# Second expert matmul in three fp32r passes, with split tiles from GpSimd and VectorE

## The chip, the cores and the metric

The kernel runs on one core of a Trainium2 chip. The metric is the device time in microseconds of one launch, the median of several runs. TensorE is PE here, VectorE DVE, ScalarE ACT, GpSimd POOL, and SP is the engine that issues most DMAs.

## The reference, cut to what matters

Two layers, each `x = x + attention(layernorm(x)) + experts(layernorm(x))`, on x of 4 batches by 512 tokens by 128. The change touches the experts of the second layer alone, four recursions over four dense experts:

```python
for r in range(R):                        # R = 4, E = 4, F = 512, H = 128
    flat = cur.reshape(-1, h)
    logits = flat @ Wg[r] + bg[r]
    vals, idx = jax.lax.top_k(logits, TOPK)
    w = jax.nn.softmax(vals, axis=-1)
    cw = jnp.sum(jax.nn.one_hot(idx, E, dtype=flat.dtype) * w[..., None], axis=1)
    hmid = jax.nn.gelu(jnp.einsum('nh,ehf->enf', flat, W1) + b1[:, None, :])
    y = jnp.einsum('enf,efh->enh', hmid, W2) + b2[:, None, :]
    out = jnp.einsum('ne,enh->nh', cw, y)
    cur = cur + out.reshape(b, s, h)
```

Beside it the second layer has a softmax attention with 16 heads of width 8.

## The kernel before, in words

The first layer takes the first 550 us and is not touched. The second runs in 16 rounds, R = 4 i + r: batch i (of four, 512 tokens each), recursion r. A round holds the expert recursion r of batch i, and the attention of four heads (the r-th quarter) of the same batch. Every engine has its own hand-written order of instructions, and semaphores (`ROUND[...]`) tie the orders together. An engine takes its instructions strictly in that order.

PE's order of a round is at the end of `round_` in the tensor block, below. Its pieces: `scores(t)` (t = 0 to 3, 128 queries each, four heads, into the four banks of `quad`), `logits`, `hidden(n)` (n = 0 to 15: expert n // 4, 128 of its 512 hidden columns; three fp32r passes by `mm3`: high by high, low weight by high, high weight by low), `outputs(n)` (the same n, second matmul, summed over the four tiles of an expert into one bank; plain fp32, which PE runs as two passes, L1311), `turn_maxima`, `turned(t)`, `values(R, t)`, and `rows(R + 1)`, which makes queries and keys of the next round. In the first round of a batch there come also `project_v`, `turn_attention` and `attention_out`, the last two for the batch before.

A value in fp32r has fewer bits than fp32. A tile is split into a rounded copy (high) and a subtraction of the two (low); three passes over them keep the accuracy of fp32.

ACT does the gelu of each hidden tile (L530) out of banks 4 and 5, in turns, into `hd`, which has 16 tiles; `hidden(n)` waits for gelu n - 2. Then it does four exps (L545), and the rows' high parts.

DVE's order of a round: split `cur` (L877, L878), `gates` (L840 to L851), `heads` (L816 to L820), in the first round of a batch the copy of V (L886), then `smax(0)`, `weigh` (L856, L857), `smax(1)`, `smax(2)`, the result of the batch before where there is one (L827), `smax(3)`, the split of the maxima (L895 to L899), `qm` (L901), `expert(0)` to `expert(2)` (L867 scales, L873 adds to `cur`), `rows(R + 1)` (L808, L810), `expert(3)`. `smax(t)` (L861) takes the row maximum out of `quad`, and `scores(t + 1)` on PE waits for it.

POOL has nothing to do in the rounds. Before them it clears some tiles, makes W1's low part (L968) and adds a bias to `x1` (L971).

Of the kernel before, what the change touches and what calls it, by code (L numbers as in the profile page):

```python
# [69 lines left out]
def build(nc, A, out, const_d, dbg=None):  # L70
    with ExitStack() as ctx:
        def sb(name, shape, dt=F32):
            return ctx.enter_context(nc.sbuf_tensor(name, shape, dt))
# [130 lines left out]
        xH = sb("xH", [P, B * S], F32R)  # L204
        xL = sb("xL", [P, B * S], F32R)
# [31 lines left out]
        N_ROUNDS = ("xn_split", "w1_split", "w1_low", "cur_split", "rows_ready", "rows_high", "rows_taken", "v_ready", "v_taken", "scores_ready",  # L237
# [30 lines left out]
        def _(sp):  # L268
# [33 lines left out]
            sp.dma_start(W2[:, :, :, :], A["L1_ffn_W2"].rearrange("e (a q) h -> q e a h", q=P)).then_inc(w2_loaded, 16)  # L302
# [253 lines left out]
        def _(dve):  # L556
# [272 lines left out]
            def round_(R):  # L829
# [86 lines left out]
        def _(pool):  # L916
# [52 lines left out]
            pool.wait_ge(l2_loaded, 16 * N_2)  # L969
            pool.wait_ge(l2_norm_step, B)  # L970
            pool.tensor_tensor(x1[:, :, :], x1[:, :, :], boB[:, :].unsqueeze(1).broadcast_to([P, B * NT, P]), ALU.add).then_inc(l2_pool_step, 1)  # L971

        @block.tensor
        def _(pe):
# [237 lines left out]
            def rows(R):  # L1212
                i, r = divmod(R, R1)
                bs = slice(i * S, (i + 1) * S)
# [39 lines left out]
            def round_(R):  # L1254
                i, r = divmod(R, R1)
                bs = slice(i * S, (i + 1) * S)
                high, low = (xH[:, bs], xL[:, bs]) if r == 0 else (cH[:, :], cL[:, :])
# [46 lines left out]
                def outputs(n):  # L1304
# [102 lines left out]
```

## Time and profile before

| | us |
|---|---|
| median of 3 runs | 1234.76 (1231.03 to 1237.84) |
| the profiled execution | 1235.15 |
| its span | 1233.4 |
| PE busy | 1062.5 (86%) |
| DVE busy | 762.0 (62%) |
| ACT busy | 600.8 (49%) |
| POOL busy | 230.3 (19%) |
| PE clock granted, mean of the span | 0.953 |

The span runs from the first to the last instruction. The rounds take the second half of it, from 580 us on. The share that PE is busy is a mean over both layers; in the rounds it is near the whole.

### The profile page before, as it was taken

The numbers are of one execution on the slowest core, as the hardware profiler recorded it, in microseconds if no ns is written. First come the engines' busy times: TensorE is split into PE (matmuls) and PEld (weight loads), VectorE is DVE, ScalarE is ACT, GpSimd is POOL, SyncE is SP. The second block draws the span as 40 slices with busy tenths as digits, with TensorE's granted clock in tenths as the row PEclk, the third lists the DMA queues.
The fourth block names the chain that finished last, engine by engine and source line by source line (L and its number), as shares of the span: only waits on it lengthen the run. The fifth ranks groups of instructions, "written<-read, shape, count | busy, mean of one in ns | idle before, by whom it ended". The sixth has DMA issues, their size and how long they took to land.

```text
span 1233.4 us, 16163 instructions
## 1 busy us (share of the span) xinstructions
PE 1062.5 (86%) x6126; PEld 644.6 (52%) x6126; DVE 762.0 (62%) x1315; ACT 600.8 (49%) x879; POOL 230.3 (19%) x179
## 2 busy tenths in 40 slices
PE   2757877887787787893999999999999999999998
PEld 2535655656565565593455445544554455544553
DVE  5996867778686777528465445544555456544662
ACT  2233344443444343342655555555655566556653
POOL 3444535454454533004000000000000000000000
PEclk9878989898898999996999999999999999999999
DMA  7000000000000000202000001000010000011000
GB/s 199 1 0 1 1 0 0 0 0 0 0 0 0 1 1 2 69 2 68 35 35 34 1 35 43 35 1 35 35 43 1 35 35 35 3 41 35 35 35 9
DMA packets 15317, 29.02 MB, mean 24 GB/s; under 512 B 5568, under 2 KB 9428, under 8 KB 13216
## 3 DMA queue, kind: packets, MB, share of 16 engines
q1 hardware_dynamic: 12400, 27.05, 6.5%
q10 hardware_dynamic: 2864, 1.24, 0.5%
q8 instruction: 36, 0.59, 0.2%
q14 instruction: 17, 0.14, 0.0%
HBM read 27.11 MB, written 1.18 MB: 23 GB/s over the span
## 4 chain that ended last, share of the span: by engine, by line
PE 62%; DVE 21%; ACT 9%; issue 5%; POOL 2%; DMA 1%; DVEq 0%; POOLq 0%; ACTq 0%; SPq 0%
PE bank L1311 16%; PE bank L985 6%; PE bank L1228 4%; PE bank L987 4%; PE bank L986 4%; ACT ex L545 2%; PE bank L1082 2%; PE quad L1277 2%; ACT hd L530 2%; DVE arena L678 2%; PE bank L1034 2%; PE quad L1267 2%; DVE arena L727 2%; DVE sm L682 2%; DVE sm L684 2%
## 5 line engine op out<-in xcount | busy, mean ns | idle before, releaser
L1311 PE MATMUL bank<-hd,W 128*128 128x512 f32 x512 | 244.5, 605 | 0.0
L530 ACT ACTIVATE hd<-bank,b1c 128x512 f32<-128x512 f32 x256 | 176.2, 688 | 96.6 <-PE bank L987 95.6
L867 DVE SCALAR_TENSOR_TENSOR add<-bank,b2T,cwB 128x512 f32<-128x512 f32 x64 | 48.0, 751 | 201.8 <-PE bank L1311 201.8
L545 ACT ACTIVATE ex<-quad 128x2048 f32<-128x2048 f32 x64 | 120.1, 1877 | 94.1 <-PE quad L1277 94.1
L861 DVE TENSOR_REDUCE mx<-quad 128x4 f32<-128x2048 f32 x64 | 146.5, 2288 | 30.9 <-PE quad L1267 30.9
L1311 PEld LDWEIGHTS bank<-hd,W 128*128 128x128 f32 x512 | 90.6, 189 | 116.5 <-issue 97.1
L359 ACT ACTIVATE arena<-quad 128x512 f32<-128x512 f32 x128 | 72.5, 590 | 55.6 <-PE quad L987 53.5
L985 PE MATMUL bank<-cH,W1h 128*128 128x512 f32 x192 | 86.3, 449 | 5.6 <-DVE cL L878 2.7
L986 PE MATMUL bank<-cH,W1l 128*128 128x512 f32 x192 | 76.0, 396 | 0.0
L987 PE MATMUL bank<-cL,W1h 128*128 128x512 f32 x192 | 75.8, 395 | 0.0
L1228 PE MATMUL bank<-ex,Vx 128*32 128x512 f32 x512 | 68.2, 605 | 0.0
L938 POOL TENSOR_TENSOR arena<-arena,gg 128x512 f32<-128x512 f32 x32 | 43.6, 1362 | 91.1 <-DVE arena L671 91.1
L985 PEld LDWEIGHTS bank<-cH,W1h 128*128 128x128 f32 x192 | 35.9, 187 | 38.1 <-ACT hd L530 22.6
L1034 PE MATMUL quad<-Wbd,arena 128*64 128x128 f32 x576 | 53.4, 344 | 0.0
L1031 PE MATMUL quad<-Bhl,pair 128*128 128x512 f32 x36 | 23.1, 643 | 32.8 <-POOL Bhl L955 25.6
L946 POOL TENSOR_TENSOR arena<-arena,sm 128x512 f32<-128x512 f32 x32 | 37.3, 1165 | 71.3 <-DVE sm L694 71.3
L1267 PE MATMUL quad<-kx,qx 32*128 32x512 f32 x256 | 32.6, 498 | 19.0 <-DVE qx L810 12.7
L1034 PEld LDWEIGHTS quad<-Wbd,arena 128*64 128x64 f32 x576 | 42.2, 175 | 12.4 <-issue 12.4
L942 POOL TENSOR_TENSOR arena<-arena 128x512 f32<-128x512 f32 x32 | 41.0, 1282 | 33.9 <-DVE arena L678 33.9
L955 POOL TENSOR_TENSOR Bhl<-Bst,Bhl 2x512 fp32r<-2x512 f32 x32 | 39.9, 1256 | 31.3 <-ACT Bhl L368 31.3
L663 DVE TENSOR_REDUCE sm<-arena 128x8 f32<-128x512 f32 x32 | 21.8, 680 | 38.6 <-ACT arena L392 38.4
L1082 PE MATMUL bank<-arena,cst 128*34 128x512 f32 x64 | 35.9, 645 | 9.0 <-POOL arena L950 8.0
(287 smaller groups left out, 2082.9 us busy)
## 6 DMA issues: line engine op xcount, KB each, us to landing
cwB<-gate_rows SPq DMA_DIRECT2D x16, 1024.0 KB, 4.6
ex<-in_L_ffn_W SPq DMA_DIRECT2D x1, 1024.0 KB, 5.8
out<-fin SPq DMA_DIRECT2D x4, 256.0 KB, 2.3
arena<-in_L_attn_gamma ACTq DMA_DIRECT2D x1, 512.0 KB
arena<-in_L_attn_theta ACTq DMA_DIRECT2D x1, 512.0 KB
arena<-in_L_attn_wk SPq DMA_DIRECT2D x1, 512.0 KB, 10.5
arena<-in_L_attn_wv SPq DMA_DIRECT2D x1, 512.0 KB, 9.9
arena<-in_L_attn_wq SPq DMA_DIRECT2D x1, 512.0 KB, 11.5
```

What stands on the lines that cost most here:

```text
L359: act.activation(dst, bank[2 + m % 2][:, :], ACT.Copy).then_inc(CHUNK["proj_taken"], 1)
L530: act.activation(hd[:, n, :], bank[4 + n % 2][:, :], ACT.Gelu_apprx_tanh, bias=b1c[:, n:n + 1]).then_inc(ROUND["gelu_ready"], 1)
L545: act.activation(ex[:, t % 2, :, :], quad[:, :, :], ACT.Exp, scale=float(AD) ** -0.5).then_inc(ROUND["exps_ready"], 1)
L861: dve.tensor_reduce(mx[:, t, :], quad[:, :, :], AX_X, ALU.max, negate=True).then_inc(ROUND["score_max"], 1)
L985: pe.matmul(to, lh, rh, start=start, stop=False, skip_group_check=True)
L986: pe.matmul(to, ll, rh, start=False, stop=False, skip_group_check=True)
L987: return pe.matmul(to, lh, rl, start=False, stop=stop, skip_group_check=True)
L1034: last = pe.matmul(to[64 * k:64 * k + 64, a * P:(a + 1) * P], T[:, 4 * hf + a, 2 * g + k, :], Wbd[:, 2 * g + k, 4 * hf + a, :], start=Fals ...
L1082: pe.matmul(bank[6 + u % 2][0:34, :], pair_t, gw[:, u, :], start=True, stop=True)
L1228: last = pe.matmul(bank[5][32 * h:32 * h + 32, :], Vx[:, t, QH * r + h, :], ex[:, t % 2, h, :], start=(t == 0), stop=(t == NT - 1), skip_g ...
L1267: last = pe.matmul(quad[:, h, :], qx[rows_, R % 2, t * P:(t + 1) * P], kx[rows_, R % 2, :], start=True, stop=True)
L1311: last = pe.matmul(bank[4 if e % 2 else 6][:, :], W2[:, e, a, :], hd[:, n, :], start=(a == 0), stop=(a == NF - 1))
```

## The change

The second expert matmul becomes three fp32r passes by `mm3`. Its right side is a ring of 12 pairs of tiles, `hdh` (high) and `hdl` (low); tile m = 16 R + n goes to place m % 12. ACT's gelu now writes into eight fp32 tiles, four for even n, which lie in the memory of `xn`, and four for odd n. POOL makes all highs and the lows of even n, DVE the lows of odd n. Gelu m waits for the low of tile m - 8, POOL's high for the outputs of tile m - 12. The order of PE is another: `outputs(0)` to `outputs(3)` come ahead of `hidden(12)`, and of the rest fewer stand behind `rows(R + 1)`. W2 is loaded into the second half of `ex`, and split at the start like W1, by DVE and POOL. The split of the normed input (`xH`, `xL`) keeps two batches instead of four; that of batches 2 and 3 is made by POOL at the end of rounds 4 and 8. POOL's addition to `x1` comes after round 0.

```diff
-        hd = sb("hd", [P, E1 * NF, S])
-        W2 = sb("W2", [P, E1, NF, P])
+        RING = 3 * NF
+        hdl = sb("hdl", [P, RING, S], F32R)
+        hdh = sb("hdh", [P, RING, S], F32R)
+        hd = [xn[:, :, :].rearrange("p (k t) d -> p k (t d)", k=4), sb("hd", [P, 4, S])]
+        W2h = sb("W2h", [P, E1, F1], F32R)
+        W2l = sb("W2l", [P, E1, F1], F32R)
...
@@ scalar, round_
-                    if R:
-                        act.wait_ge(ROUND["outputs_ready"], E1 * (R - 1) + n // NF + 1)
-                    act.activation(hd[:, n, :], bank[4 + n % 2][:, :], ACT.Gelu_apprx_tanh, bias=b1c[:, n:n + 1]).then_inc(ROUND["gelu_ready"], 1)
+                    m = E1 * NF * R + n
+                    if m >= 8:
+                        act.wait_ge(ROUND["odd_low" if n % 2 else "even_low"], (m - 8) // 2 + 1)
+                    act.activation(hd[n % 2][:, m // 2 % 4, :], bank[4 + n % 2][:, :], ACT.Gelu_apprx_tanh, bias=b1c[:, n:n + 1]).then_inc(ROUND["gelu_ready"], 1)
@@ vector, before the rounds
-                link(dve.tensor_copy(xH[:, bs], xn2T[:, bs]))
-                dve.tensor_tensor(xL[:, bs], xn2T[:, bs], xH[:, bs], ALU.subtract).then_inc(ROUND["xn_split"], 1)
+                if b < 2:
+                    link(dve.tensor_copy(xH[:, b, :], xn2T[:, bs]))
+                    dve.tensor_tensor(xL[:, b, :], xn2T[:, bs], xH[:, b, :], ALU.subtract).then_inc(ROUND["xn_split"], 1)
...
+            dve.wait_ge(w2_loaded, 16)
+            dve.tensor_copy(W2h[:, :, :], W2r[:, :, :]).then_inc(ROUND["w2_split"], 1)
@@ vector, round_
+                def low(n):
+                    m = E1 * NF * R + n
+                    dve.wait_ge(ROUND["tile_high"], m + 1)
+                    dve.tensor_tensor(hdl[:, m % RING, :], hd[n % 2][:, m // 2 % 4, :], hdh[:, m % RING, :], ALU.subtract).then_inc(ROUND["odd_low"], 1)
...
                 smax(0)
                 weigh()
+                low(1)
                 smax(1)
+                low(3)
+                low(5)
                 smax(2)
                 if r == 0 and i:
                     result(i - 1)
+                low(7)
                 smax(3)
...
+                low(9)
                 expert(0)
+                low(11)
+                low(13)
                 expert(1)
+                low(15)
                 expert(2)
@@ gpsimd
-            pool.wait_ge(l2_loaded, 16 * N_2)
-            pool.wait_ge(l2_norm_step, B)
-            pool.tensor_tensor(x1[:, :, :], x1[:, :, :], boB[:, :].unsqueeze(1).broadcast_to([P, B * NT, P]), ALU.add).then_inc(l2_pool_step, 1)
+            pool.wait_ge(ROUND["w2_split"], 1)
+            pool.tensor_tensor(W2l[:, :, :], W2r[:, :, :], W2h[:, :, :], ALU.subtract).then_inc(ROUND["w2_low"], 1)
+
+            def high(R, n):
+                m = E1 * NF * R + n
+                pool.wait_ge(ROUND["gelu_ready"], m + 1)
+                if m >= RING:
+                    pool.wait_ge(ROUND["outputs_ready"], (m - RING) // NF + 1)
+                pool.tensor_copy(hdh[:, m % RING, :], hd[n % 2][:, m // 2 % 4, :]).then_inc(ROUND["tile_high"], 1)
+
+            def low(R, n):
+                m = E1 * NF * R + n
+                pool.wait_ge(ROUND["tile_high"], m + 1)
+                pool.tensor_tensor(hdl[:, m % RING, :], hd[n % 2][:, m // 2 % 4, :], hdh[:, m % RING, :], ALU.subtract).then_inc(ROUND["even_low"], 1)
+
+            for R in range(B * R1):
+                for n in range(0, E1 * NF, 2):
+                    high(R, n)
+                    high(R, n + 1)
+                    low(R, n)
+                if R % R1 == 0 and 0 < R < R1 * (B - 1):
...
+                if R == 0:
+                    pool.wait_ge(l2_loaded, 16 * N_2)
+                    pool.wait_ge(l2_norm_step, B)
+                    pool.tensor_tensor(x1[:, :, :], x1[:, :, :], boB[:, :].unsqueeze(1).broadcast_to([P, B * NT, P]), ALU.add).then_inc(l2_pool_step, 1)
@@ tensor, outputs and round_
-                    pe.wait_ge(ROUND["gelu_ready"], E1 * NF * R + n + 1)
-                    last = pe.matmul(bank[4 if e % 2 else 6][:, :], W2[:, e, a, :], hd[:, n, :], start=(a == 0), stop=(a == NF - 1))
+                    m = E1 * NF * R + n
+                    pe.wait_ge(ROUND["odd_low" if n % 2 else "even_low"], m // 2 + 1)
+                    c = slice(a * P, (a + 1) * P)
+                    last = mm3(bank[4 if e % 2 else 6][:, :], W2h[:, e, c], W2l[:, e, c], hdh[:, m % RING, :], hdl[:, m % RING, :], start=(a == 0), stop=(a == NF - 1))
...
-                hidden(10), hidden(11), scores(3), hidden(12)
+                hidden(10), hidden(11), scores(3)
+                if R == 0:
+                    pe.wait_ge(ROUND["w2_low"], 1)
+                outputs(0), outputs(1), outputs(2), outputs(3)
                 if r == 0 and i:
                     attention_out(i - 1)
-                hidden(13), hidden(14), hidden(15)
-                outputs(0), outputs(1)
+                hidden(12), hidden(13), hidden(14), hidden(15)
                 turn_maxima()
-                outputs(2), outputs(3), turned(0), outputs(4), outputs(5), turned(1), values(R, 0), outputs(6), outputs(7), turned(2), values(R, 1)
-                outputs(8), outputs(9), turned(3), values(R, 2), outputs(10), outputs(11)
+                outputs(4), outputs(5), turned(0), outputs(6), outputs(7), outputs(8), turned(1), values(R, 0), outputs(9), outputs(10)
+                turned(2), values(R, 1), outputs(11), outputs(12), turned(3), values(R, 2), outputs(13), outputs(14)
                 if R < LAST:
                     rows(R + 1)
-                outputs(12), outputs(13), outputs(14), outputs(15), values(R, 3)
+                outputs(15), values(R, 3)
```

## Rows read from the trace of the kernel before

**Rows 1.** From the page: the span, and the chain that ended last.

```profile
span 1233.4 us, 16163 instructions
...
PE 62%; DVE 21%; ACT 9%; issue 5%; POOL 2%; DMA 1%; DVEq 0%; POOLq 0%; ACTq 0%; SPq 0%
PE bank L1311 16%; PE bank L985 6%; PE bank L1228 4%; PE bank L987 4%; PE bank L986 4%; ACT ex L545 2%; PE bank L1082 2%; PE quad L1277 2%; ACT hd L530 2%; DVE arena L678 2%; PE bank L1034 2%; PE quad L1267 2%; DVE arena L727 2%; DVE sm L682 2%; DVE sm L684 2%
```

**Rows 2.** Timeline of PE, round 9: start, us, engine, line, operands, shape, count.

```profile
947.25 1.05 PE L1286 MATMUL bank<-Wg,cur 128*128 128x4 f32 x8
...
956.85 0.51 PE L1267 MATMUL quad<-kx,qx 32*128 32x512 f32 x4
...
959.93 0.50 PE L1267 MATMUL quad<-kx,qx 32*128 32x512 f32 x4
...
963.37 0.40 PE L987 MATMUL bank<-cL,W1h 128*128 128x512 f32 x1
963.61 1.88 PE L1311 MATMUL bank<-hd,W 128*128 128x512 f32 x4
965.33 0.60 PE L1340 MATMUL bank<-cst,Mt 128*128 128x128 f32 x4
...
981.42 3.59 PE L1311 MATMUL bank<-hd,W 128*128 128x512 f32 x8
...
984.95 1.06 PE L1228 MATMUL bank<-ex,Vx 128*32 128x512 f32 x8
...
986.58 1.05 PE L1286 MATMUL bank<-Wg,cur 128*128 128x4 f32 x8
```

**Rows 3.** Timeline of DVE, the same round.

```profile
950.35 0.17 DVE L851 SCALAR_TENSOR_TENSOR gt<-lg,gt 128x16 f32<-128x16 f32 x1
...
951.35 2.28 DVE L861 TENSOR_REDUCE mx<-quad 128x4 f32<-128x2048 f32 x1
...
957.40 2.29 DVE L861 TENSOR_REDUCE mx<-quad 128x4 f32<-128x2048 f32 x1 [0.88 <-PE quad L1267]
...
982.30 0.74 DVE L810 SCALAR_TENSOR_TENSOR qx<-hi,cst,quad 128x512 fp32r<-128x512 f32 x1
```

**Rows 4.** Timeline of ACT, the same round: the first two gelus.

```profile
949.50 1.39 ACT L530 ACTIVATE hd<-bank,b1c 128x512 f32<-128x512 f32 x2 [0.86 <-PE bank L987]
```

**Rows 5.** Timeline of DVE, round 8, the first of a batch.

```profile
922.04 0.69 DVE L827 TENSOR_TENSOR fin<-bank,x 128x512 f32<-128x512 f32 x1 [3.52 <-PE bank L1251]
```

**Rows 6.** Timelines of POOL and DVE near 566 us; two lines' minimum, median, maximum (ns).

```profile
565.73 4.61 POOL L968 TENSOR_TENSOR W1l<-ex,W1h 128x2048 fp32r<-128x2048 f32 x1 [7.87 <-DVE W1h L795]
570.30 4.94 POOL L971 TENSOR_TENSOR x<-x,boB 128x2048 f32<-128x2048 f32 x1
...
566.01 4.87 DVE L792 TENSOR_TENSOR xL<-xn2T,xH 128x512 fp32r<-128x512 f32 x1
570.81 4.71 DVE L791 CAST xH<-xn2T 128x512 fp32r<-128x512 f32 x1
...
L680 DVE TENSOR_TENSOR sm<-eta,sm x32: 151/158/1253, 62.8 to 462.1; 128x8 f32<-128x8 f32 x32
...
L671 DVE TENSOR_TENSOR arena<-quad,sm x32: 690/691/692, 57.3 to 450.5; 128x512 f32<-128x512 f32 x32
```

**Rows 7.** Groups of POOL by shape: busy us, mean ns, then idle before.

```profile
L942 POOL TENSOR_TENSOR arena<-arena 128x512 f32<-128x512 f32 x32 | 41.0, 1282 | 33.9 <-DVE arena L678 33.9
...
L965 POOL MEMSET Mt<- 128x512 f32 x1 | 0.5, 549 | 0.0
```

**Rows 8.** Timeline of PE in round 4, and a stretch's busy time and granted clock.

```profile
750.07 0.51 PE L1267 MATMUL quad<-kx,qx 32*128 32x512 f32 x4 [1.58 <-DVE mx L861]
...
750.00:754.00 4.00, 3.93 (x16) 0.65 0.00 0
```

**Rows 9.** Timeline of DVE between the two layers.

```profile
564.42 1.22 DVE L795 CAST W1h<-ex 128x2048 fp32r<-128x2048 f32 x1
...
577.46 0.75 DVE L808 SCALAR_TENSOR_TENSOR kx<-hi,cst,quad 128x512 fp32r<-128x512 f32 x1
```

More of the change, by code:

```diff
@@ L191, in build @@
         ex = sb("ex", [P, 2, QH, S])
-        hd = sb("hd", [P, E1 * NF, S])
-        W2 = sb("W2", [P, E1, NF, P])
+        RING = 3 * NF
[4 more added lines that the diff above has]
+        W2l = sb("W2l", [P, E1, F1], F32R)
         W1r = ex[:, :, :, :].rearrange("p a q s -> p (a q) s")[:, 0:4, :]
+        W2r = ex[:, :, :, :].rearrange("p a q s -> p (a q) s")[:, 4:8, :]
         W1h = sb("W1h", [P, E1, F1], F32R)
         W1l = sb("W1l", [P, E1, F1], F32R)
-        wr = hd[:, 0:2, :].rearrange("p k (q c) -> p k q c", q=NQ)
+        wr = hd[1][:, 0:2, :].rearrange("p k (q c) -> p k q c", q=NQ)
         wrh = sb("wrh", [P, 2, NQ, QW], F32R)
@@ L203, in build @@
         xn2T = sb("xn2T", [P, B * S])
-        xH = sb("xH", [P, B * S], F32R)
-        xL = sb("xL", [P, B * S], F32R)
+        xH = sb("xH", [P, 2, S], F32R)
+        xL = sb("xL", [P, 2, S], F32R)
         cur = sb("cur", [P, 2, S])
@@ L236, in build @@
         xn2_turned, xn2_turned_taken, l2_w_turned, l2_w_taken, l2_w_split = sem("xn2_turned"), sem("xn2_turned_taken"), sem("l2_w_turned"), sem("l2_w_taken"), sem("l2_w_split")
-        N_ROUNDS = ("xn_split", "w1_split", "w1_low", "cur_split", "rows_ready", "rows_high", "rows_taken", "v_ready", "v_taken", "scores_ready",
+        N_ROUNDS = ("xn_split", "w1_split", "w1_low", "w2_split", "w2_low", "xn_high", "tile_high", "even_low", "odd_low", "cur_split", "rows_ready", "rows_high", "rows_taken", "v_ready", "v_taken", "scores_ready",
             "score_max", "maxima_high", "maxima_split", "maxima_turned", "q_ready", "turned_ready", "exps_ready", "hidden_ready",
@@ L301, in _ @@
             sp.dma_start(W1r[:, :, :], A["L1_ffn_W1"].rearrange("e h f -> h e f")).then_inc(w1_loaded, 16)
-            sp.dma_start(W2[:, :, :, :], A["L1_ffn_W2"].rearrange("e (a q) h -> q e a h", q=P)).then_inc(w2_loaded, 16)
+            sp.dma_start(W2r.rearrange("q e (a h) -> q e a h", a=NF), A["L1_ffn_W2"].rearrange("e (a q) h -> q e a h", q=P)).then_inc(w2_loaded, 16)
             def store(b):
@@ L968, in _ @@
             pool.tensor_tensor(W1l[:, :, :], W1r[:, :, :], W1h[:, :, :], ALU.subtract).then_inc(ROUND["w1_low"], 1)
-            pool.wait_ge(l2_loaded, 16 * N_2)
-            pool.wait_ge(l2_norm_step, B)
-            pool.tensor_tensor(x1[:, :, :], x1[:, :, :], boB[:, :].unsqueeze(1).broadcast_to([P, B * NT, P]), ALU.add).then_inc(l2_pool_step, 1)
+            pool.wait_ge(ROUND["w2_split"], 1)
[16 more added lines that the diff above has]
+                if R % R1 == 0 and 0 < R < R1 * (B - 1):
+                    i = R // R1
+                    pool.wait_ge(ROUND["rows_ready"], 2 * R)
+                    pool.tensor_copy(xH[:, (i + 1) % 2, :], xn2T[:, (i + 1) * S:(i + 2) * S]).then_inc(ROUND["xn_high"], 1)
+                    pool.wait_ge(ROUND["xn_high"], i)
+                    pool.tensor_tensor(xL[:, (i + 1) % 2, :], xn2T[:, (i + 1) * S:(i + 2) * S], xH[:, (i + 1) % 2, :], ALU.subtract).then_inc(ROUND["xn_split"], 1)
+                if R == 0:
+                    pool.wait_ge(l2_loaded, 16 * N_2)
+                    pool.wait_ge(l2_norm_step, B)
+                    pool.tensor_tensor(x1[:, :, :], x1[:, :, :], boB[:, :].unsqueeze(1).broadcast_to([P, B * NT, P]), ALU.add).then_inc(l2_pool_step, 1)
         @block.tensor
@@ L1213, in rows @@
                 i, r = divmod(R, R1)
-                bs = slice(i * S, (i + 1) * S)
                 pe.wait_ge(ROUND["xn_split"], i + 1)
@@ L1217, in rows @@
                     pe.wait_ge(ROUND["exps_ready"], NT * R)
-                mm3(quad[:, 0, :], wrh[:, 1, r, :], wrl[:, 1, r, :], xH[:, bs], xL[:, bs]).then_inc(ROUND["rows_ready"], 1)
-                mm3(quad[:, 1, :], wrh[:, 0, r, :], wrl[:, 0, r, :], xH[:, bs], xL[:, bs]).then_inc(ROUND["rows_ready"], 1)
+                mm3(quad[:, 0, :], wrh[:, 1, r, :], wrl[:, 1, r, :], xH[:, i % 2, :], xL[:, i % 2, :]).then_inc(ROUND["rows_ready"], 1)
+                mm3(quad[:, 1, :], wrh[:, 0, r, :], wrl[:, 0, r, :], xH[:, i % 2, :], xL[:, i % 2, :]).then_inc(ROUND["rows_ready"], 1)
             def values(R, t):
@@ L1256, in round_ @@
                 bs = slice(i * S, (i + 1) * S)
-                high, low = (xH[:, bs], xL[:, bs]) if r == 0 else (cH[:, :], cL[:, :])
+                high, low = (xH[:, i % 2, :], xL[:, i % 2, :]) if r == 0 else (cH[:, :], cL[:, :])
                 now = xn2T[:, bs] if r == 0 else cur[:, i % 2, :]
```

1 line of the change is left out of this document (removed).

## The prediction

> **What bounds the kernel now.** I began with the page. The span is 1233.4 us, TensorE (PE) holds 62% of the chain that ended last, and the line to be changed, L1311, alone holds 16% of it [rows 1]. Then I read the timeline of PE over one round of the sixteen (R = 9, the second of its batch); below, t is the time since that round's logits began, at 947.25. The next logits start at 986.58, so a round lasts 39.3 us, and PE has hardly a gap in it [rows 2]. In the timeline of VectorE (DVE) of the same round the reader is to see a second chain beside PE's: a row maximum of 2.29 us, a set of scores on PE, the next maximum, four times over. The scores 1 to 3 come one by one out of a single set of banks (`quad`), so each waits for the maximum before. DVE sits only 0.88 us idle between two of them [rows 3], and scores 2 and 3 start at t = 9.6 and 12.7, very soon after the maximum that they need. PE bounds the round, and this DVE chain is less than 1 us behind it. GpSimd (POOL) does nothing in these rounds.
>
> **What the three passes save.** Four outputs take 981.42 to 984.95, eight fp32 passes of 0.44 us: 0.88 us an output. A 128x512 fp32r pass takes from 963.37 to 963.61, 0.24 us; three make 0.70 us [rows 2]. The saving is 0.18 us an output, 2.9 us a round, 46 us over 256 outputs, if nothing else moves.
>
> **What the operands cost.** Each of 16 gelu tiles a round needs a copy to fp32r on POOL (high), and a subtraction (low): the even ones on POOL, the odd ones on DVE. A POOL subtraction of this size is in the trace, 1.28 us [rows 7]. A POOL copy is not. Its bounds are the memset of a 128x512 tile, 0.55 us, which writes as much and reads nothing, and the two-input operation, 1.28 us. Two read streams take about twice one, so one stream is some 0.6 us and a fixed part: I take 0.70, nearer to the memset. The Trainium skill (GPSIMD Engine Reference, 4.1 Engine selection) calls a one-input operation on GpSimd roughly line rate, which would be under 0.6 us; the sum below would then be some 10 us lower. So POOL has 2 x 0.70 + 1.28 = 2.7 us a pair, 21.4 us a round, while the gelus come in pairs every 2.1 us or so: POOL works without a break from t = 2.9, when the first gelu is done (949.50 + 0.69 [rows 4]), until well into the outputs. In throughput that fits in 39.3 us.
>
> **What POOL does to DVE.** This is the step that decides. While POOL ran two long operations (565.73 to 570.34, and on to 575.24), a DVE subtraction of 128x512 with both inputs in SBUF took 4.87 us, where 0.69 is what this size takes, and the cast behind it took 4.71: the first ended 0.5 us after POOL's first, the second 0.3 us after POOL's second [rows 6]. So such an operation waits for the POOL instruction that runs, gets in when it ends, and the next one of DVE waits for a whole further POOL instruction, which was already queued. Even a 128x8 multiply, 0.16 us by its median, took 1.25 at the longest. An operation that reads PSUM was never longer than 0.692 in 32 [rows 6], so the maxima, `qm` and the scaling of the experts are free. What has to wait in a round: the end of the gates, the two small steps of `weigh`, eight new lows (0.69 each), three small steps after the last maximum, and the four additions to `cur`.
>
> Walked through that round, with POOL busy all the time in the pattern 0.70, 0.70, 1.28:
> - The last gate step comes at t = 3.1 [rows 3], just behind POOL's first copy: 0.55 late. Maximum 0 ends at 6.9 instead of 6.4.
> - `weigh` (two waits) ends at 8.8, low(1) at 10.2. Before, maximum 1 only waited for scores 1. Now it runs 10.2 to 12.5, and scores 2 start at 12.6 instead of 9.6: PE stands still for some 2.5 us.
> - low(3) and low(5) end at 13.6 and 15.0, maximum 2 at 17.2, scores 3 start at 17.4 instead of 12.7: another stall of about 2 us.
> - Then PE has four outputs and four hidden tiles, 8 x 0.70, to 23.5. DVE does low(7) to 18.3, maximum 3 to 20.6, and the three small steps with their waits to 23.5. So `turn_maxima` starts at 23.6, against 18.1 before (965.33).
> - Behind it stood 21.2 us of the old round, with 14 outputs; now 12 are left: 21.2 - 14 x 0.88 + 12 x 0.70 = 17.3. The further lows (9 to 15) and POOL's last pairs are ready before their outputs.
> - At the end only output 15 stands between the rows and the next logits, where there were four. DVE makes `kx` and `qx` until 983.04, 1.6 us after PE ended the rows (981.42 [rows 2, 3]). They stand in DVE's queue ahead of the last expert, whose output is now ready 0.8 us after the rows: it is 0.8 us late, and with it the next logits.
> A round is 23.6 + 17.3 + 0.8 = 41.7, so +2.4.
>
> **Other parts.** In the three first rounds of a batch (R = 4, 8, 12) DVE writes the result of the batch before between two maxima; it waited 3.5 us for it [rows 5]. `attention_out` now stands behind four outputs, and low(7), maximum 3 and the small steps behind the result: about 3.6 us on top, 6.0 a round. Before such a round the next logits don't need `cur`, which gives back 0.7 each. At the start the split of xn2 for batches 2 and 3 and POOL's 4.94 us addition leave the way of DVE, the cast of W2 comes, 1.22 us as that of W1: behind the subtraction that ended at 570.88 it makes `kx` start near 572.1 instead of 577.46 [rows 6, 9], -5.3. POOL's low of W2 (about 4.6 us) ends under round 0's first hidden tiles. The addition now comes at the end of round 0, where a DVE addition can wait for it: +2. The split of xn2 on POOL (2 us, in three rounds) has POOL to itself at a round's end. Weight loads, more instructions, and the new semaphores: nothing, they hide under passes of 0.24 us as L987's do; if not, 0.1 us a round.
>
> **The clock.** In one round a stall of PE of 1.58 us was followed by a stretch at a granted clock of 0.65 on the mean, that is partly at 1.2 instead of 2.4 GHz [rows 8]. PE will now stand still for 2 us or more twice a round. Three such us at half speed cost 1.6 us where PE has no slack, which is so after the second stall. I take it for half of the rounds, 8 x 1.6 = 13; bounds 0 and 26.
>
> **Sum,** against the profiled execution's 1235.15 us (span 1233.4 and 1.75 around it; the median of the runs shown, 1234.76, is the same within 0.4): 12 x 2.4 + 3 x 6.0 - 3 x 0.7 + (2.4 - 5.3 + 2) + 13 = 57. Forecast 1292 us.
>
> **Rivals.**
> - *POOL's copy costs as much as its subtraction* (1.28). Each pair is then 3.8 us, all waits are longer, POOL ends its eighth pair near t = 40 and output 14 waits for it: a round of some 45.5, 1235 + 16 x 6.2 + 11 = 1345. For it: no copy is in the trace. Against: memsets of 0.55.
> - *Half the waits*: POOL idles between gelus (a copy of 0.55, PE's stalls holding the gelus back), so DVE often finds it free. The two stalls of PE together shrink from 4.7 to some 3 us, and no clock is lost: 1250.
> - *No clash* (ends on the other side). If DVE's operations on SBUF run beside POOL's, as its reductions do, the chain grows by the lows alone: low(1) 0.7, low(3) and low(5) 1.4, of which the time for the scores hides about half; scores 3 are 0.9 late. A round is 39.3 - 2.9 + 0.8 + 0.9 = 38.1; with the start, 1235 - 19 - 5 = 1211. It decides once the mean wait falls below about a quarter of a POOL instruction. Against it stand 4.87, 4.71 and 1.25 [rows 6].
> - *The passes bring nothing*: each new fp32r pass takes 0.29 us, because its operands come fresh from other engines. Then 46 us more, 1338. Against: the 768 passes of the hidden tiles.
>
> **How the numbers follow.** Forecast (1270 to 1315) 0.58, dear copy 0.15, half the waits 0.13, no clash 0.07, no gain from passes 0.04, anything else slower 0.03. Range 1240 to 1345: it leaves out no clash, and what lies beyond the dear copy. Anything within 0.5% (about what a measurement of this kernel can tell from no change; 1229 to 1241) needs a case between no clash and half the waits: 0.03. Faster 0.07, slower 0.90.
>
> **What would show it.** In the profile after: L1311 gone, in its place three passes 0.24 us apart; POOL copies of 0.70 us x256; the DVE lows with a mean near 1.3 us instead of 0.69, and `weigh`'s steps of 0.17 near 0.9; PE waits for DVE's maximum (L861's) grown from 1.6 in a few rounds to over 4 us in each, at scores 2 and 3; the next logits 3.1 us after the rows end; granted clock below 1.00 in many rounds. If the lows take 0.69 and the maxima still come 3.1 us apart, the main step is wrong; if PE waits in the outputs for a low of POOL, the dear copy is right.

## The result, and the profile after

| | before | after |
|---|---|---|
| median, us | 1233.54 (1231.03 to 1237.84, 4 runs) | 1248.82 (1245.84 to 1249.70, 4 runs) |
| span of the profiled execution | 1233.4 | 1243.7 |
| PE, DVE, POOL busy | 1062.5, 762.0, 230.3 | 1038.1, 902.8, 577.2 |
| mean granted clock of the span | 0.953 | 0.943 |

The changed kernel takes 1.0116 of the time of the one before, with a 95% interval of 1.0081 to 1.0151. It is slower, by 15 us; the forecast was 57 us slower. It lies in the stated range and has the forecast sign, but its size is a quarter of the forecast one. The number is that of the rival "half the waits" (1250), but by luck: that rival had GpSimd often idle and no clock lost. In the trace GpSimd has some 22 us of work in a round that is not the first of its batch, with only 1.1 to 3.0 us idle between its first and its last instruction, and the lower clock cost 12 us. In a second measurement beside its variants the ratio was 1.0119 [1.0066, 1.0171].

The page of the profile after: span, busy times, and the chain that ended last.

```profile
span 1243.7 us, 17443 instructions
...
PE 1038.1 (83%) x6382; PEld 703.0 (57%) x6382; DVE 902.8 (73%) x1440; ACT 601.3 (48%) x879; POOL 577.2 (46%) x568
...
PE 49%; DVE 36%; issue 6%; ACT 6%; POOL 2%; ACTq 1%; DVEq 0%; POOLq 0%
DVE mx L870 9%; PE bank L1034 8%; PE bank L1036 6%; PE bank L1035 6%; PE bank L1276 4%; DVE hdl L875 4%; PE bank L1131 2%; DVE arena L684 2%; PE quad L1325 2%; PE quad L1083 2%; PE bank L1083 2%; DVE arena L733 2%; DVE sm L688 2%; DVE sm L690 2%; PE bank L1156 2%
```

Against [rows 1] the span grew by 10.3 us. PE lost 13 points of its share of the chain, DVE gained 15. The three lines of `mm3` (L1034 to L1036), which now make hidden tiles and outputs both, hold 20% of it, where L1311 and the three lines of `mm3` (L985 to L987) held 30%. The largest single line is the row maximum on DVE (L870, L861 before), and DVE's new subtraction (L875) is in the chain too.

Groups of the same page: line, engine, operation, operands, shapes, count, then busy us and mean ns, then the idle time before them.

```profile
L999 POOL CAST hdh<-xn 128x512 fp32r<-128x512 f32 x128 | 82.8, 647 | 286.1 <-ACT xn L536 286.0
L1004 POOL TENSOR_TENSOR hdl<-xn,hdh 128x512 fp32r<-128x512 f32 x128 | 172.8, 1350 | 0.0
...
L870 DVE TENSOR_REDUCE mx<-quad 128x4 f32<-128x2048 f32 x64 | 146.0, 2282 | 1.4 <-PE quad L1315 1.2
...
L875 DVE TENSOR_TENSOR hdl<-hd,hdh 128x512 fp32r<-128x512 f32 x128 | 108.0, 862 | 0.0
...
L999 POOL CAST hdh<-hd 128x512 fp32r<-128x512 f32 x128 | 96.3, 752 | 11.9 <-ACT hd L536 9.0
```

A copy of 128x512 on POOL, which the forecast put between 0.55 and 1.28 us and took as 0.70, has a mean of 0.65 and 0.75 with its waits, and a median of 0.61 and 0.62 in the two groups. POOL's subtraction is 1.35 us on the mean. DVE's odd lows (L875) have a mean of 0.86 against 0.69 without waits; the forecast was near 1.3.

DVE's small steps in the groups by shape, from 574 us on: `weigh` (L865, L866), the steps behind the last maximum (L913, L916), and the last step of the gates (L860), each 0.16 to 0.19 us where nothing holds it up.

```profile
L866 DVE TENSOR_TENSOR cw<-gt 128x16 f32<-128x16 f32 x16 | 13.8, 863 | 0.5
L913 DVE CAST mh<-mx 128x16 fp32r<-128x16 f32 x16 | 13.5, 841 | 0.5
...
L916 DVE COPY Mt<-mh 128x16 f32<-128x16 f32 x16 | 8.1, 509 | 0.5
L865 DVE TENSOR_SCALAR gt<-gt 128x16 f32<-128x16 f32 x16 | 8.0, 499 | 0.0
L860 DVE SCALAR_TENSOR_TENSOR gt<-lg,gt 128x16 f32<-128x16 f32 x16 | 7.9, 493 | 0.5
```

Timeline of PE in round 9 after, which answers to [rows 2].

```profile
949.74 1.06 PE L1334 MATMUL bank<-Wg,cur 128*128 128x4 f32 x8 [0.77 <-DVE cur L887]
...
960.93 0.50 PE L1315 MATMUL quad<-kx,qx 32*128 32x512 f32 x4
...
965.38 0.51 PE L1315 MATMUL quad<-kx,qx 32*128 32x512 f32 x4 [1.31 <-DVE mx L870]
...
973.42 0.60 PE L1390 MATMUL bank<-cst,Mt 128*128 128x128 f32 x4
...
988.44 0.39 PE L1034 MATMUL bank<-hdh,W2h 128*128 128x512 f32 x1
...
991.50 1.06 PE L1334 MATMUL bank<-Wg,cur 128*128 128x4 f32 x8 [0.76 <-DVE cur L887]
```

The logits of this round begin at 949.74 and the next at 991.50, 41.8 us (39.3 before). The waits stand where they were named: PE idle 1.31 us ahead of scores 3, and 0.77 ahead of the next logits. But scores 2, at t = 11.2, came with no idle time ahead of them: the forecast had 12.6 and a stall of 2.5. `turn_maxima` starts at t = 23.7, the rows end at 988.44, and from there to the next logits it is 3.06 us (forecast 3.1).

That `turn_maxima` meets its forecast of 23.6 here is luck, for two stretches of round 9 ran at a lower clock. The first of them (from, to, length, busy, count, clock), and the scores 2 and 3 of round 5, whose logits begin at 784.52 and which has no such stretch:

```profile
952.00:956.00 4.00, 4.00 (x14) 0.57 0.00 0
...
795.80 0.50 PE L1315 MATMUL quad<-kx,qx 32*128 32x512 f32 x4 [1.46 <-DVE mx L870]
799.62 0.51 PE L1315 MATMUL quad<-kx,qx 32*128 32x512 f32 x4 [0.66 <-DVE mx L870]
```

In round 5 the stalls are 1.46 and 0.66 us, not 2.5 and 2, and `turn_maxima` starts at t = 21.6, 2.0 us earlier than forecast. In the three other rounds of this kind that are at full clock up to there it is 21.5 or 21.6.

Over the sixteen rounds, those that are not the first of their batch last 40.1 us on the mean of the eleven whole ones (39.3 before; forecast 41.7, and 0.8 more for the clock). Rounds 5 and 14, at full clock throughout, last 39.6. The first rounds of batches 1 to 3 last 45.6 (43.5 before, forecast +6.0). Round 0's logits begin 4.9 us earlier, at 574.8 instead of 579.7.

Timelines of DVE and of POOL, the same round, around the lows 3 and 5.

```profile
960.52 2.60 DVE L875 TENSOR_TENSOR hdl<-hd,hdh 128x512 fp32r<-128x512 f32 x2
...
968.82 1.23 DVE L916 COPY Mt<-mh 128x16 f32<-128x16 f32 x1
```

```profile
960.27 1.28 POOL L1004 TENSOR_TENSOR hdl<-xn,hdh 128x512 fp32r<-128x512 f32 x1
961.50 1.08 POOL L999 CAST hdh<-xn 128x512 fp32r<-128x512 f32 x1
962.52 1.07 POOL L999 CAST hdh<-hd 128x512 fp32r<-128x512 f32 x1
...
968.73 1.27 POOL L1004 TENSOR_TENSOR hdl<-xn,hdh 128x512 fp32r<-128x512 f32 x1
```

Here the mechanism is to be seen in the first three lines of POOL. DVE's two subtractions, 0.69 us each alone, took 2.60 together. The first had to wait for POOL's subtraction (until 961.55), and got in ahead of the copy that stood ready, which therefore shows 1.08 us instead of 0.61. Then the second waited for this copy and held up the next. Each engine waits for one instruction of the other, in turns. So POOL waits as well: in the whole trace 48 of its 256 copies took over 0.9 us (median 1.08) and 19 of its 128 subtractions over 1.5 (median 1.73), while 81 of the 128 lows of DVE took less than 0.75 us, which is to say that they waited for nothing. Below it, a copy of 16 columns (L916), 0.18 us alone, took 1.23 beside a subtraction of POOL.

### The profile page after: what moved, and what is told of

Same layout as the page of the kernel before. It is cut to its first block, busy times and chain, and to the rows that moved or that the text cites. A ratio compares the mean times of both kernels' runs of the same rounds, so it can differ in the third digit from the quotient of the medians.

```text
span 1243.7 us, 17443 instructions
## 1 busy us (share of the span) xinstructions
PE 1038.1 (83%) x6382; PEld 703.0 (57%) x6382; DVE 902.8 (73%) x1440; ACT 601.3 (48%) x879; POOL 577.2 (46%) x568
## 4 chain that ended last, share of the span: by engine, by line
PE 49%; DVE 36%; issue 6%; ACT 6%; POOL 2%; ACTq 1%; DVEq 0%; POOLq 0%
DVE mx L870 9%; PE bank L1034 8%; PE bank L1036 6%; PE bank L1035 6%; PE bank L1276 4%; DVE hdl L875 4%; PE bank L1131 2%; DVE arena L684 2%; PE quad L1325 2%; PE quad L1083 2%; PE bank L1083 2%; DVE arena L733 2%; DVE sm L688 2%; DVE sm L690 2%; PE bank L1156 2%
## 5 line engine op out<-in xcount | busy, mean ns | idle before, releaser
L999 POOL CAST hdh<-xn 128x512 fp32r<-128x512 f32 x128 | 82.8, 647 | 286.1 <-ACT xn L536 286.0
L1004 POOL TENSOR_TENSOR hdl<-xn,hdh 128x512 fp32r<-128x512 f32 x128 | 172.8, 1350 | 0.0
L536 ACT ACTIVATE xn<-bank,b1c 128x512 f32<-128x512 f32 x128 | 88.0, 687 | 148.8 <-PE bank L1036 147.9
L870 DVE TENSOR_REDUCE mx<-quad 128x4 f32<-128x2048 f32 x64 | 146.0, 2282 | 1.4 <-PE quad L1315 1.2
L1034 PE MATMUL bank<-hdh,W2h 128*128 128x512 f32 x256 | 111.0, 434 | 0.7 <-DVE hdl L875 0.4
L875 DVE TENSOR_TENSOR hdl<-hd,hdh 128x512 fp32r<-128x512 f32 x128 | 108.0, 862 | 0.0
L536 ACT ACTIVATE hd<-bank,b1c 128x512 f32<-128x512 f32 x128 | 88.0, 687 | 37.8 <-PE bank L1036 36.3
L999 POOL CAST hdh<-hd 128x512 fp32r<-128x512 f32 x128 | 96.3, 752 | 11.9 <-ACT hd L536 9.0
L1036 PE MATMUL bank<-hdl,W2h 128*128 128x512 f32 x256 | 101.3, 396 | 0.0
L1035 PE MATMUL bank<-hdh,W2l 128*128 128x512 f32 x256 | 101.2, 395 | 0.0
L1034 PE MATMUL bank<-cH,W1h 128*128 128x512 f32 x192 | 89.8, 468 | 5.2 <-DVE cL L892 2.7
L1034 PEld LDWEIGHTS bank<-hdh,W2h 128*128 128x128 f32 x256 | 48.4, 189 | 56.5 <-issue 35.5
L1036 PE MATMUL bank<-cL,W1h 128*128 128x512 f32 x192 | 79.6, 415 | 0.0
L1315 PE MATMUL quad<-kx,qx 32*128 32x512 f32 x256 | 32.7, 499 | 41.9 <-DVE mx L870 34.1
L1034 PEld LDWEIGHTS bank<-cH,W1h 128*128 128x128 f32 x192 | 38.4, 200 | 36.1 <-ACT xn L536 11.5
```

The costliest lines, as they stand in the source:

```text
L536: act.activation(hd[n % 2][:, m // 2 % 4, :], bank[4 + n % 2][:, :], ACT.Gelu_apprx_tanh, bias=b1c[:, n:n + 1]).then_inc(ROUND["gelu_ready ...
L870: dve.tensor_reduce(mx[:, t, :], quad[:, :, :], AX_X, ALU.max, negate=True).then_inc(ROUND["score_max"], 1)
L875: dve.tensor_tensor(hdl[:, m % RING, :], hd[n % 2][:, m // 2 % 4, :], hdh[:, m % RING, :], ALU.subtract).then_inc(ROUND["odd_low"], 1)
L999: pool.tensor_copy(hdh[:, m % RING, :], hd[n % 2][:, m // 2 % 4, :]).then_inc(ROUND["tile_high"], 1)
L1004: pool.tensor_tensor(hdl[:, m % RING, :], hd[n % 2][:, m // 2 % 4, :], hdh[:, m % RING, :], ALU.subtract).then_inc(ROUND["even_low"], 1)
L1034: pe.matmul(to, lh, rh, start=start, stop=False, skip_group_check=True)
```

## The experiments

All ratios are against the kernel before, in runs on the same chip; one hundredth is 12.4 us.

**Cutting GpSimd's work (e1), and VectorE's lows too (e3).**

```diff
-pool.tensor_copy(hdh[:, m % RING, :], hd[n % 2][:, m // 2 % 4, :])
+pool.tensor_copy(hdh[:, m % RING, 0:8], hd[n % 2][:, m // 2 % 4, 0:8])
...
 the same for POOL's low; in e3 for DVE's low too; the tiles are cleared once ahead
```

All but 8 of the 512 columns of these tiles then stay zero, and the experts' outputs are wrong. The time alone is read.

> The changed kernel (1248.8 us, profile 1246 to 1250), with GpSimd's highs and lows cut from 512 columns to 8, so that the rest of each split tile stays zero and the experts' outputs are wrong; all waits and orders stay. Theory A (VectorE waits for GpSimd's instructions, and these waits sit in the chain of maxima): the steps of weigh fall back from medians of 0.38 and 1.21 us to 0.17 each, the odd lows from 0.86 to 0.69 on the mean, TensorE's waits for the maxima from 34 us to some 15, and the time to about 1228 us (with some 3 us lost once for clearing the tiles). Theory B (the lows themselves, as work in VectorE's queue, and the order cost the gain, the port little): 1243 us or more.

> The changed kernel with GpSimd's highs and lows and VectorE's lows all cut to 8 columns (outputs of the experts wrong); what is left is the three passes, the order and the waits. Theory A and B alike: TensorE's saving of 46 us (0.18 us in each of 256 outputs) shows, less some 12 us for the end of the round (kx and qx ahead of the last expert) and 5 us gained at the start: 1203 us, bounds 1195 to 1212. Rival C (the passes bring nothing in the rounds, or the new order alone costs some 40 us): over 1225 us.

Measured: e1 0.978 [0.974, 0.982], 1211 us; e3 0.978 [0.974, 0.982], 1208 us. The work of GpSimd's instructions costs 0.034 of 1235, 42 us, all of the loss and more. It is not a wait for their results: in the changed kernel's rounds PE and DVE never sat idle for a tile of POOL, and ACT once, for 0.7 us. What goes with the work is the waits on DVE: `weigh`'s second step falls from a mean of 0.86 us to 0.18, the lows from 0.86 to 0.69, and PE's waits for maxima from 34.1 to 8.3 us over the whole kernel. The first logits of e1 start at 581.7 us, 7 later than the changed kernel's 574.8 (3 were allowed for clearing the tiles), so within the rounds GpSimd's work costs more than 42 us, not less. The lows as work in DVE's queue cost little: e3's median is 2.5 us below e1's, and the ratios don't differ. Theory A holds, and its price was underestimated in the expectation (1228). Theory B falls.

**The new order alone (e4), and its back part alone (e6),** in the kernel before, with fp32 outputs and no work on GpSimd. The edit of e6:

```diff
-outputs(2), outputs(3), turned(0), outputs(4), outputs(5), turned(1), values(R, 0), outputs(6), outputs(7), turned(2), values(R, 1)
-outputs(8), outputs(9), turned(3), values(R, 2), outputs(10), outputs(11)
+outputs(2), outputs(3), outputs(4), outputs(5), turned(0), outputs(6), outputs(7), outputs(8), turned(1), values(R, 0), outputs(9), outputs(10)
+turned(2), values(R, 1), outputs(11), outputs(12), turned(3), values(R, 2), outputs(13), outputs(14)
 if R < LAST:
     rows(R + 1)
-outputs(12), outputs(13), outputs(14), outputs(15), values(R, 3)
+outputs(15), values(R, 3)
```

> The kernel before (1233.5 us), fp32 outputs and all, with the changed kernel's order of TensorE alone. Theory: only one output stands between the rows and the next logits, so VectorE's kx and qx delay the last expert by 0.6 to 0.8 us in 12 rounds, and the result of three batches comes later (2 us each): 1247 us. Rival (the order is harmless, the whole loss lies with the splits): 1234 us.

> The kernel before with the back part of the new order alone: 15 outputs (fp32) ahead of the rows and one behind, where there were four behind; the hidden tiles and the first outputs stand as before. The full new order gave 1.017 [1.013, 1.021]. Theory D: the gap of TensorE ahead of the next logits (kx and qx stand ahead of the last expert on VectorE) grows by 0.7 us, and the clock falls behind it, so the back part alone gives nearly all of that, 1.013 to 1.017 (1251 to 1256 us by the median of before), and the granted clock of the rounds falls from 0.99 to 0.97 or less. Rival E: the loss comes from the front part (four outputs ahead of hidden 12): below 1.006.

Measured: e4 1.017 [1.013, 1.021]; e6 1.018 [1.014, 1.022]. The whole loss lies in the back part, and it is larger than its own gap. Timeline of PE in e6 where a round begins, and granted clock of the stretches (length, busy, count, clock):

```profile
999.55 1.05 PE L1286 MATMUL bank<-Wg,cur 128*128 128x4 f32 x8 [0.61 <-DVE cur L873]
...
1001.37 0.39 PE L987 MATMUL bank<-cL,W1h 128*128 128x512 f32 x1
1001.61 0.39 PE L985 MATMUL bank<-cH,W1h 128*128 128x512 f32 x1
...
1002.16 0.63 PE L987 MATMUL bank<-cL,W1h 128*128 128x512 f32 x1
1002.59 1.05 PE L1235 MATMUL bank<-cst,ob 128*128 128x128 f32 x4
...
996.00:1000.00 4.00, 3.38 (x21) 1.00 0.01 2
1000.00:1004.00 4.00, 3.78 (x18) 0.74 0.00 0
1004.00:1008.00 4.00, 4.00 (x17) 0.83 0.00 0
```

PE stands idle for 0.61 us ahead of the logits, which are eight matmuls of only four columns and take another microsecond, and in the hidden tiles behind them the passes grow from 0.24 to 0.43 us apart: 0.74 of full clock in this stretch, 0.83 in the next. The kernel before has 0.14 us of idle time there, and a clock of 1.00. With the gap, longer by some 0.4 us, and the 1.6 us that the slow stretch costs, this round of e6 lasts 41.3 us instead of 39.3. The clock fell behind the logits in all twelve rounds of this kind. Theory D holds. What decides is not the gap alone, though: e3 has a gap of 0.77 us at the same place, and there the clock fell in one of the twelve. What else it takes isn't shown; in e3 most of each split tile is zero, and DVE and POOL have far less to do.

Between e3 (0.978) and e4 (1.017), both in the new order and the first with nearly no splitting, stand the passes: 0.039, 48 us. Some of it is clock: from 580 to 1190 us e3 was granted 0.99 and e4 0.97, which is worth about 12 us. So the passes themselves bring between 36 and 48, and some 4 us more if e3's later start (582.0 us for the first logits, 577.6 in e4) is put down to the clearing of its tiles. The rounds at full clock say the same: 37.2 us in e3, 39.7 in e4, 2.5 us a round or 40 in all. The forecast had 46.

**GpSimd busy beside the kernel before (e5), and the same with gaps (e8).**

```diff
+for R in range(B * R1):
+    for n in range(0, E1 * NF, 2):
+        for k in range(3):
+            pool.wait_ge(ROUND["gelu_ready"], E1 * NF * R + n + min(k, 1) + 1)
+            pool.wait_ge(spare_step, c - 2)      # e8: c
+            # k < 2: a copy, else a subtraction, into spare[:, k, :]
```

> The kernel before, whose result stays as it was, with work on GpSimd that nobody uses: behind the gelus, in each round, 16 copies of 128x512 and 8 subtractions into a tile of its own. Nobody waits for GpSimd, so what changes is contention alone. Theory A: weigh and the small steps behind the last maximum wait, weigh 1 us or so ahead of maximum 1, which had 0.3 us to spare: 0.6 us a round and some clock, 1244 us. Rival (sharing costs nothing unless one waits for GpSimd's result): 1234 us.

> As e5_pool_beside (the kernel before with unused GpSimd work, 1.062), but each GpSimd instruction waits for the one before it. In e5 VectorE's 16-column cast behind the last maximum waited 5.9 us in most rounds, past five GpSimd instructions. Theory S: instructions of GpSimd that wait for nothing follow each other without giving the shared access back; with a wait between them VectorE gets in at the next end, the cast waits at most 1.3 us, and the ratio falls to 1.02 or less. Rival T: a cast is passed over whatever the waits: 1.05 or more.

Measured: e5 1.062 [1.057, 1.067], e8 1.005 [1.003, 1.007]. Nobody reads what GpSimd makes here, and it costs 77 us: far more than I had expected. Timelines of DVE and POOL in e5, behind the last maximum:

```profile
1004.28 2.29 DVE L863 TENSOR_REDUCE mx<-quad 128x4 f32<-128x2048 f32 x1 [0.78 <-PE quad L1282]
1006.61 5.91 DVE L897 CAST mh<-mx 128x16 fp32r<-128x16 f32 x1
1012.55 0.18 DVE L900 COPY Mt<-mh 128x16 f32<-128x16 f32 x1
```

```profile
1006.53 1.29 POOL L985 TENSOR_TENSOR spare<-xn2T 128x512 fp32r<-128x512 f32 x1
1007.76 1.17 POOL L983 CAST spare<-xn2T 128x512 fp32r<-128x512 f32 x2
1008.89 1.26 POOL L985 TENSOR_TENSOR spare<-xn2T 128x512 fp32r<-128x512 f32 x1
1010.10 1.17 POOL L983 CAST spare<-xn2T 128x512 fp32r<-128x512 f32 x2
1011.23 1.26 POOL L985 TENSOR_TENSOR spare<-xn2T 128x512 fp32r<-128x512 f32 x1
```

A cast of 16 columns takes 5.91 us, 0.17 of it work. It comes late in 12 of the 16 rounds, and `turn_maxima` (L1355) waits for what follows it:

```profile
PE bank L1355 <- DVE Mt L901: 44.5, 13, 3.7
```

That is 44.5 of the 77 us. The cast comes while POOL's subtraction of 1006.53 runs and gets in only when POOL's work of the round is over, at 1012.5: six further instructions of POOL (four rows) passed it, each following the last at once. In e8 the same cast, beside the same work with gaps of about 0.14 us:

```profile
1006.46 0.39 DVE L897 CAST mh<-mx 128x16 fp32r<-128x16 f32 x1
...
1005.47 1.36 POOL L983 CAST spare<-xn2T 128x512 fp32r<-128x512 f32 x2
1006.97 1.31 POOL L985 TENSOR_TENSOR spare<-xn2T 128x512 fp32r<-128x512 f32 x1
```

It takes 0.39 us. The two numbers that Theory S named came true. Its reason isn't shown: in e5's own trace, in the same stream without gaps, the second step of `weigh` gets in after one subtraction of POOL (997.08 to 998.36) and never took more than 1.22 us.

```profile
997.18 1.21 DVE L859 TENSOR_TENSOR cw<-gt 128x16 f32<-128x16 f32 x1
```

In the changed kernel, too, POOL's instructions follow each other at once, and no wait of DVE was longer than one of them (except behind POOL's 5 us addition in round 0); the same cast (L913) took 1.22 us at the most. Why it is passed over in e5 alone isn't settled: the order of operations and the tiles differ as well as the waits.

**GpSimd's instructions chained in the changed kernel (e11).**

```diff
 pool.wait_ge(ROUND["gelu_ready"], m + 1)
+if m:
+    pool.wait_ge(ROUND["tile_high" if n % 2 else "even_low"], m if n % 2 else m // 2)
...
-pool.wait_ge(ROUND["tile_high"], m + 1)
+pool.wait_ge(ROUND["tile_high"], m + 2)
```

> The changed kernel, each GpSimd instruction of the rounds waiting for the one before it, which left gaps of 0.1 to 0.2 us between them in e8 and took the ratio there from 1.062 to 1.005. Theory S: VectorE then gets in at the next end at the latest, weigh's second step falls from a median of 1.21 us to under 0.6, and the ratio from 1.012 to about 1.00. Rival T: VectorE never waited for more than one instruction here, so that the gaps give little (1.008 to 1.015), and GpSimd's stream is 3 us a round longer.

> The changed kernel as it is, beside its variants on the same chip: 1.012 of before, as measured (1.008 to 1.015).

Measured: e11 1.010 [1.006, 1.015], the changed kernel again 1.012 [1.007, 1.017]. The groups of e11:

```profile
L875 DVE TENSOR_TENSOR hdl<-hd,hdh 128x512 fp32r<-128x512 f32 x128 | 137.6, 1094 | 0.0
L866 DVE TENSOR_TENSOR cw<-gt 128x16 f32<-128x16 f32 x16 | 4.2, 265 | 0.5
```

The second step of `weigh` fell from a mean of 0.86 us to 0.27, more than Theory S asked for, but the lows rose from 0.86 to 1.09, which is more in sum. PE's waits for maxima stayed (34.1 us in the changed kernel, 34.3 here), and so did the time. Rival T had the time right: in this order the chain moves the waits and does not shorten them.

**The lows one place further back (e7), and the attention's output earlier (e9).**

```diff
 smax(0)
 weigh()
-low(1)
 smax(1)
-low(3)
-low(5)
+low(1)
 smax(2)
+low(3)
+low(5)
 ... result
-low(7)
 smax(3)
 ... split of the maxima
+low(7)
 e9, on PE:
-outputs(0), outputs(1), outputs(2), outputs(3)
-if r == 0 and i: attention_out(i - 1)
+outputs(0)
+if r == 0 and i: attention_out(i - 1)
+outputs(1), outputs(2), outputs(3)
```

> The changed kernel with VectorE's odd lows moved one place back: low(1) behind maximum 1, low(3) and low(5) behind maximum 2, low(7) behind the split of the maxima. The subtractions and GpSimd's work stay as they are. Theory A: what costs is where the waits stand in the chain of maxima; TensorE's waits for maxima fall by 1 to 1.5 us a round, and the time to 0.98 of the changed kernel, 1225 to 1232 us. Rival: outputs 1 and 3 now wait for their lows and the time is within 0.5% of the changed kernel (1249).

> As e7_dve_order, and attention_out of the batch before stands behind the first output instead of the fourth. Theory: in three rounds VectorE's result, maximum 3 and turn_maxima come 2 us earlier, 4 to 7 us in all below e7. Rival: attention_out then waits for ScalarE's copy, and nothing is gained.

Measured: e7 0.991 [0.988, 0.995], 1224 us; e9 0.982 [0.978, 0.986], 1215 us. The same 128 subtractions, in which DVE even waits longer (mean 1.03 us instead of 0.86), cost 25 us less one place further on. The waits of PE for a maximum between 600 and 1200 us, in total, times, longest, after and in e7 (L1315 is `scores`):

```profile
PE quad L1315 <- DVE mx L870: 28.3, 27, 1.6
```

```profile
PE quad L1315 <- DVE mx L870: 8.1, 12, 1.6
```

PE's idle time there falls from 28.3 to 8.1 us, near the 4.7 of the kernel before. The earlier `attention_out` gives some 10 us more, where 4 to 7 were expected; 8 of them are in the three first rounds, which fall from 44.5 to 41.9 us each.

**Three outputs behind the rows (e10), and with the chain (e12).**

```diff
 outputs(0)
 if r == 0 and i: attention_out(i - 1)
-outputs(1), outputs(2), outputs(3)
+outputs(1)
 hidden(12), hidden(13), hidden(14), hidden(15)
 turn_maxima()
-outputs(4), outputs(5), turned(0), outputs(6), outputs(7), outputs(8), turned(1), values(R, 0), outputs(9), outputs(10)
-turned(2), values(R, 1), outputs(11), outputs(12), turned(3), values(R, 2), outputs(13), outputs(14)
+outputs(2), outputs(3), turned(0), outputs(4), outputs(5), outputs(6), turned(1), values(R, 0), outputs(7), outputs(8)
+turned(2), values(R, 1), outputs(9), outputs(10), turned(3), values(R, 2), outputs(11), outputs(12)
 if R < LAST:
     rows(R + 1)
-outputs(15), values(R, 3)
+outputs(13), outputs(14), outputs(15), values(R, 3)
```

> As e9_both_orders (0.982), with two outputs instead of four ahead of hidden 12 and three instead of one behind the rows. Theory D: the gap of TensorE ahead of the logits falls from 0.77 to 0.2 us and the clock stays up behind it, as e6 showed from the other side (1.018 for the reverse step): 1.3 us a round, 0.965 of before. Rival: the two outputs that leave the front make TensorE wait for the split of the maxima instead (turn_maxima), and the ratio stays at 0.98.

> e10 and e11 together: both orders, three outputs behind the rows, and the GpSimd instructions chained. If both effects hold and do not overlap, 0.955 to 0.965 of before; if the chain brings nothing, as e10.

Measured: e10 0.975 [0.971, 0.979], 1205 us; e12 0.968 [0.964, 0.973], 1196 us. In e10 PE's idle time ahead of the logits is back at 0.14 us, the clock fell behind none of them (in e9 behind eight of twelve), and that of the span is 0.949 instead of 0.941. This is Theory D from the other side. But the time is 0.8% less than e9's, not the 1.8% that the reverse step cost in e6, and 0.975 where 0.965 was expected. The rival came true in part: PE now waits for the split of the maxima, 0.5 us in each of twelve rounds, and not at all in e9.

```profile
PE bank L1390 <- DVE Mt L916: 5.9, 12, 0.5
```

e12 is the best version: 1196 us, 4.3% below the changed kernel and 3.2% faster than the kernel before. The intervals of the two ratios overlap, but all four times of e12 (1194 to 1201 us) lie below all four of e10 (1204 to 1206), and PE's waits for maxima fall from 11.8 us to 6.3, as much as in the kernel before. So the chain very likely brings some 9 us in this order, where it brought nothing in e11. The page of e12:

```profile
span 1192.9 us, 17454 instructions
...
PE 1025.7 (86%) x6382; PEld 693.5 (58%) x6382; DVE 894.7 (75%) x1440; ACT 602.4 (50%) x879; POOL 614.4 (52%) x568
...
PEclk9878989898899999898899999999999999999999
```

PE is at 86% again in a shorter span, and the granted clock is 0.9 or above in each of the last twenty slices.

## Why the prediction was right and wrong

- **The saving of the passes, 46 us: right within what can be told.** 36 to 52 by e3 against e4, 40 by their rounds at full clock.
- **DVE waits for GpSimd's instructions: right as a mechanism.** The forecast (1292) and the rival without a clash (1211) lie 81 us apart; e1 shows 42 us for it. That e1 takes 1211 as well is partly luck: it lost 7 us at the start and some to the clock, which that rival did not count.
- **The size of these waits: the step that failed.** The walk had POOL "busy all the time in the pattern 0.70, 0.70, 1.28", each step and low behind most of a POOL instruction, hence two stalls of PE, 2.5 and 2 us a round, and +2.4 us a round in the sum. Measured, PE's idle time for maxima grew from 6.3 to 34.1 us, 1.7 a round, not 4.5; `turn_maxima` started at 21.6 in a round at full clock, not at 23.6; and such a round lasted 39.6 us, 0.3 more than before, where 2.4 more were forecast. With the clock in it the mean is +0.8.
- **Which waits were too long.** Up to `turn_maxima` the walk has 6.7 us of waiting in a round, the trace 3.3 (means over the sixteen rounds, less the times alone):

| wait, us a round | walk | measured |
|---|---|---|
| last step of the gates | 0.55 | 0.3 |
| the two steps of `weigh` | 1.6 | 1.0 |
| low(1) | 0.7 | 0.2 |
| low(3) and low(5) | 1.1 | 0.7 |
| low(7) | 0.4 | 0 |
| three steps behind the last maximum | 2.4 | 1.0 |

- **Why they were shorter.** The copy takes 0.61 us, not 0.70, which is a small part. POOL was nearly as busy as in the walk. What the walk left out is that POOL waits too: a low that comes as a POOL instruction ends gets in first, and the next copy takes 1.08 us instead of 0.61. That costs POOL some 31 us over the rounds, and it had room for them. This is read from the trace; no run tests it by itself.
- **The end of the round, +0.8: right,** 3.06 us from the rows' end to the next logits, 0.77 of it idle.
- **The clock, 13 us: right in size, wrong in place.** The mean clock fell from 0.953 to 0.943; half-speed time is twice the missing share, so it grew by 24 us, and cost half of that, 12. I put it behind the second stall at the scores. Of the ten drops of the clock in the rounds, eight came 1.9 to 2.7 us after a round's logits began, and one behind scores 3 (round 9). e6 and e10 show the same from both sides: with 0.6 us of idle time ahead of the logits the clock falls, with 0.14 it does not.
- **The first round of a batch, +6.0: too much,** +2.1. It rests on the same walk. e9 shows that its cause was named rightly.
- **The start, -5.3: right** as far as one pair of profiles can tell, -4.9; the changed kernel's second profile has its first logits at 573.4, another 1.4 us earlier. POOL's addition held DVE as foreseen (a pair of lows took 5.7 us there, once).
- **Dear copy, and passes that bring nothing: both fell.** The copy took 0.61 us, and the passes of the outputs come 0.23 us apart, from 988.44 to 988.67, to 988.91 in round 9.

The Trainium skill (SBUF — State Buffer, section "SBUF: two separate sides") says that the access which VectorE and GpSimd share is an exclusive lock: an instruction of GpSimd, or one of VectorE in a two-port mode or with two inputs in SBUF, has it for the whole of the instruction if it starts first, and the other is blocked. By that rule a wait ends with the instruction that runs, on either engine. The changed kernel's trace agrees both ways (1.21 us in `weigh`'s second step, beside a POOL subtraction of 1.28; a POOL copy of 1.08 us behind a low). The 5.91 us of e5 are longer than any one instruction, and there the measurement decides.

## What to carry to other kernels

Work given to an idle engine is priced by whom it makes wait, not by its own busy time: GpSimd had room for it all, and it cost 42 us through the waits of VectorE. Place an added instruction of a shared engine behind the step that someone waits for, not ahead of it; that alone was worth 25 us here. When a walk through a schedule has two engines that share an access, let both of them wait: to charge every clash to the one on the critical path doubled the price here (81 us for 42).

## What was not expected of the hardware

- A 16-column cast of VectorE was passed by a stream of GpSimd instructions for 5.9 us in e5, and not in e8, where 0.14 us lay between them. Nor was it in the changed kernel, whose stream has no gaps either, or any other step of VectorE in e5. Beside the kernel before, unused GpSimd work cost 6.2% without gaps and 0.5% with them.
- A gap of TensorE of 0.6 us ahead of small matmuls was followed by a granted clock of 0.74 and 0.83 in two stretches of 4 us; of the four stalls of 1.6 us in the kernel before, one was followed by that. A reordering that computes the same cost 1.8%, most of it by the clock.
